# A recommendation tower: fields laid out with the field as the outer index, three single-precision half-tiles, and a first chunk fetched by column halves

### Which function is being tuned?

```python
e = jnp.stack([tbl_f[ids[:, f]] for f in range(32)], axis=1)   # 512 x 32 fields x 32
def cin_layer(h, x, W, b):                                     # W: O x (H*F)
    z = jnp.einsum('bhd,bmd,ohm->bod', h, x, W.reshape(O, H, F))
    return jax.nn.relu(z + b[None, :, None])
z0 = cin_layer(e, e, W0, b0);  h1, direct0 = z0[:, :64], z0[:, 64:]
z1 = cin_layer(h1, e, W1, b1); h2, direct1 = z1[:, :64], z1[:, 64:]
z2 = cin_layer(h2, e, W2, b2)
z = jnp.sum(jnp.concatenate([direct0, direct1, z2], axis=1), axis=-1)
h = jnp.maximum(jnp.concatenate([z, dense_ctx], axis=1) @ W_top1 + b_top1, 0.0)
y = jnp.maximum(h @ W_top2 + b_top2, 0.0) @ W_top3
```

### What was edited?

- Partition p now holds field p // 4 and quarter p % 4 (before: quarter p // 32, field p % 32). The shifted tile t begins at field t instead of 4t + quarter, so one chunk's tiles are consecutive rows of the scratch; `x4` carries the quarter's shift instead. The scratch has 80 rows per chunk (before 64), written by three stores (before two).
- The field pairs at distance 16 are multiplied in tiles of 128 x 512 (before 128 x 256), and the rounded part, its rest and the rest of the weights stand in different partitions of one contraction: two matmuls of 512 columns instead of eight of 256.
- In layer 1's first pair, one half-tile of four goes through the rounded parts (before three), and three go in plain fp32 (before one). The plain ones are issued ahead of the wait for `part_lo`.
- Chunk 0 is gathered, stored and loaded as two halves of 512 columns; its loads are issued by SyncE and ScalarE. Its layer 0 runs half by half, and its layer 1's first two pairs come ahead of layer 0 of chunk 1. Four matmuls on weights (`warm_up`) precede it. The folding of weights is split, so that layer 0 waits for less of it, and the two tensors of ids come in one load.

```diff
+HALVES = (1, 4, 4, 4)
...
+ROWS = 2 * F + F // 2
...
+    scratch = nc.dram_tensor("x_fields", (NCH, ROWS, C), F32).ap()
+    halved = nc.dram_tensor("x_fields_first", (2, ROWS, HC), F32).ap()
...
@@ -86,7 +88,7 @@
         xs_lo = sb("xs_lo", [P, 2, SLO, C])
         xs_hi = sb("xs_hi", [P, SLO, C])
         xq = sb("xq", [P, XQR, Q4])
-        xq16 = sb("xq16", [P, 2, Q4])
+        x16 = sb("x16", [P, 2, HC])
...
-        prod16 = sb("prod16", [P, Q4])
-        round16 = sb("round16", [P, Q4], F32R)
-        parts16 = sb("parts16", [P, Q4], F32R)
+        prod16 = sb("prod16", [P, HC])
+        round16 = sb("round16", [P, HC], F32R)
+        parts16 = sb("parts16", [P, HC], F32R)
...
-        w16_hi = sb("w16_hi", [P, G4, O], F32R)
-        w16_lo = sb("w16_lo", [P, G4, O], F32R)
-        signs = sb("signs", [P, 1 + 2 * G4])
+        w16_signed = sb("w16_signed", [P, 2, O])
+        w16_parts = sb("w16_parts", [P, 2, O], F32R)
+        signs = sb("signs", [P, 1 + 2 * 2 + 1])
...
+        def shifted(c, at, tiles):
+            row = scratch[bass.ds(c, 1), at:at + 1, 0:1]
+            return bass.AP(row.tensor, row.offset, [[C, F], [C, tiles], [1, C]],
+                           runtime_checks=row.runtime_checks)
+        def stored(c):
+            return scratch[bass.ds(c, 1), :, :].rearrange("a m n -> (a m) n")
+        def first_x4(eng, h, loaded):
+            for q in range(G4):
+                at = (F - G4 * q) % F
+                eng.dma_start(x4[q:P:G4, 0, HC * h:HC * h + HC], halved[h, at:at + F, :]).then_inc(loaded, 16)
+        def first_shifted(eng, h, to, at, tiles, loaded):
+            row = halved[h, at:at + 1, 0:1]
+            for q in range(G4):
+                eng.dma_start(to[q:P:G4, :, HC * h:HC * h + HC],
+                              bass.AP(row.tensor, row.offset, [[HC, F], [HC, tiles], [1, HC]])).then_inc(loaded, 16)
+        def first_lo(eng, h, i, loaded):
+            first_shifted(eng, h, xs_lo[:, 0, 2 * i:2 * i + 2, :], 2 * i, 2, loaded)
+        def first_x16(eng):
+            for j, loaded in ((0, s_half_x16), (1, s_x16)):
+                for i in range(2):
+                    at = F // 2 * i
+                    eng.dma_start(x16[j:P:2, i, :], halved[j, at:at + 2 * F, :]).then_inc(loaded, 16)
...
                         out=gathered[:, k, i, :], out_offset=None, in_=table,
                         in_offset=bass.IndirectOffsetOnAxis(ap=rows[:, i:i + 1], axis=0),
-                    ).then_inc(s_gather[k], 16)
+                    ).then_inc(s_gather[k][2 * i // NBQ], 16)
             pool.wait_ge(s_rows, 1)
             for k in range(KC):
...
...
+                    wait_apart(sp, s_gather[k][h], 8 * NBQ * (g + 1))
+                for at, n in ((0, F), (F, F), (2 * F, ROWS - 2 * F)):
+                    sp.dma_start(stored(c)[at:at + n, :].rearrange("l (q n) -> (l q) n", n=Q4),
+                                 gathered[0:G4 * n, k, :, :].rearrange("p i d -> p (i d)")).then_inc(s_store[k % 2], 16)
...
+            def load_x16(c):
...
+                    at = F // 2 * i
+                    sp.dma_start(x16[:, i, :], stored(c)[at:at + 2 * F, :].rearrange("r (j n) -> (r j) n", n=HC)
+                                 ).then_inc(s_x16, 16)
...
-                wait_apart(sp, s_p16, c - 1)
-                load_xq(c, k % 2, F // 2, xq16, s_xq16)
+                wait_apart(sp, s_p16, c)
+                load_x16(c)
...
+            def store_first(h, done):
+                wait_apart(sp, s_gather[0][h], 8 * NBQ)
+                for at, n in ((0, F), (F, F), (2 * F, ROWS - 2 * F)):
+                    sp.dma_start(halved[h, at:at + n, :].rearrange("l (q n) -> (l q) n", n=HC // G4),
+                                 gathered[0:G4 * n, 0, NBQ // 2 * h:NBQ // 2 * h + NBQ // 2, :]
+                                 .rearrange("p i d -> p (i d)")).then_inc(done, 16)
             sp.dma_start(ids_sb[:], ids).then_inc(s_ids, 16)
-            sp.dma_start(first_row_sb[:], first_row).then_inc(s_ids, 16)
-            store(0, 0)
-            for c in range(2):
-                wait_stored(0, c)
-                load_x4(c, c)
-                load_lo(c, c, 0, 2, s_lo_pair0[c])
-                load_lo(c, c, 2, SLO, s_lo[c])
-                if c == 0:
-                    store(0, 1)
-                load_xq(c, c, F // 2, xq16, s_xq16)
-                load_xq(c, c, 0, xq, s_xq)
-            spread_hi(0, 0)
+            store_first(0, s_half_stored)
+            wait_apart(sp, s_half_stored, 48)
+            first_x4(sp, 0, s_half[0])
+            store_first(1, s_store[0])
+            wait_apart(sp, s_store[0], 48)
+            first_x4(sp, 1, s_x4[0])
+            first_lo(sp, 1, 1, s_lo[0])
+            first_shifted(sp, 0, xs_hi[:], SLO, SLO, s_half_hi)
+            first_shifted(sp, 1, xs_hi[:], SLO, SLO, s_hi)
+            store(0, 1)
+            wait_stored(0, 1)
+            load_x4(1, 1)
+            load_lo(1, 1, 0, 2, s_lo_pair0[1])
+            load_lo(1, 1, 2, SLO, s_lo[1])
+            wait_apart(sp, s_p16, 1)
+            load_x16(1)
+            for j in range(4):
+                sp.dma_start(xq[F * j:F * j + F, 0, :],
+                             halved[j // 2, 0:F, Q4 * (j % 2):Q4 * (j % 2) + Q4]).then_inc(s_xq[0], 16)
+            load_xq(1, 1)
             for k in range(2, KC):
                 spread(0, k)
...
@@ -437,14 +500,10 @@
                         last = relu(hid[F * q:F * q + F, s, 1, :], F * ((q + 1) % 2), F)
                     last.then_inc(s_hid, 1)
-                if rounds:
-                    variant_a()
-                    round_part(g, r - 1, 1)
-                    variant_b()
-                else:
-                    variant_b()
-                    variant_a()
+                variant_a()
...
-                if next1:
+                if not before:
+                    round_part(0, 0, 0)
+                    round_part(0, 0, 1)
+                    round_16(0, 1)
+                    round_part(0, 0, 2)
+                    copy_z0(0, 1, 3)
+                elif next1:
                     round_16(g, r + 1)
...
+            act.wait_ge(s_half_stored, 48)
+            first_lo(act, 0, 0, s_half[0])
+            first_lo(act, 0, 1, s_half[1])
+            act.wait_ge(s_store[0], 48)
+            first_lo(act, 1, 0, s_lo_pair0[0])
+            first_x16(act)
...
+            def first_layer0():
+                def product(h, i):
+                    at = slice(HC * h, HC * h + HC)
+                    return dve.tensor_tensor(prod[:, i, :, at], x4[:, 0, at].unsqueeze(1).broadcast_to([P, 2, HC]),
+                                             xs_lo[:, 0, 2 * i:2 * i + 2, at], ALU.mult)
+                dve.wait_ge(s_half[0], 32 * G4)
+                product(0, 0).then_inc(s_half_prod, 1)
+                dve.wait_ge(s_half[1], 16 * G4)
+                product(0, 1).then_inc(s_half_prod, 1)
+                dve.tensor_copy(w1_hi[:], w1b_sb).then_inc(s_fold1, 1)
+                dve.wait_ge(s_fold1, 1)
+                dve.tensor_tensor(w1_lo[:], w1b_sb, w1_hi[:], ALU.subtract).then_inc(s_fold1, 1)
+                dve.wait_ge(s_x4[0], 16 * G4)
+                dve.wait_ge(s_lo_pair0[0], 16 * G4)
+                product(1, 0).then_inc(s_prod, 1)
+                dve.wait_ge(s_lo[0], 16 * G4)
+                product(1, 1).then_inc(s_prod, 1)
+                dve.wait_ge(s_half_x16, 32)
+                dve.wait_ge(s_x16, 32)
+                dve.tensor_tensor(prod16[:], x16[:, 0, :], x16[:, 1, :], ALU.mult).then_inc(s_p16, 1)
             def parts_16(g, r):
...
                         sum_direct(g, r - 1)
                         if r == KC + 1:
                             sum_z2(g, g, 0, P)
-                pair(pairs1(g, r, i), ring1(g, r, i), hid[:, s, 0, :], xs)
+                if before or i > 0:
+                    pair(pairs1(g, r, i), ring1(g, r, i), hid[:, s, 0, :], xs)
                 if i == 1 and not next1:
                     sum_z2(NG - 1, NG - 1, 0, H)
...
@@ -686,12 +782,16 @@
                                   ALU.mult).then_inc(s_spread, 1)
             def stage(g, r):
-                if after(g, r)[1]:
+                before, next1 = after(g, r)
+                if before and next1:
                     layer0(g, r + 1)
                 for i in range(PAIRS1):
+                    if not before and i == PAIRS1 // 2:
+                        layer0(0, 1)
                     layer1(g, r, i)
...
+                if i == ODD:
+                    pe.wait_ge(s_raw, n + 1)
+                    for at in range(halves(i), 4):
+                        product(at // 2, at % 2, w1_odd[:, at // 2, :], raw, i % RAWS)
+                pe.wait_ge(s_part_lo, n + 1)
                 for j in range(2):
                     split = [half for half in range(2) if 2 * j + half < halves(i)]
                     for w, p in ((w1_hi, part_hi), (w1_hi, part_lo), (w1_lo, part_hi)):
                         for half in split:
```

(109 more changed lines are left out.)

100 lines of the change are left out of this document (45 added, 55 removed).

### What does the profiler show before the change?

The page is one execution under the profiler, slowest core; times in us unless marked ns, Lnnn a source line. Parts: engine busy times, 40 slices in busy tenths (PEclk is TensorE's granted clock), DMA queues, the critical chain, the costliest instruction groups (busy, mean ns, idle before and its releaser), DMA issues.

```text
span 618.0 us, 6218 instructions
## 1 busy us (share of the span) xinstructions
PE 572.2 (93%) x1904; PEld 322.1 (52%) x1904; DVE 531.0 (86%) x300; ACT 290.3 (47%) x244; POOL 225.7 (37%) x135
## 2 busy tenths in 40 slices
PE   0066999999999999999999999999999999999998
PEld 0033555556555555555555555555555555555457
DVE  0426999999999999999999999999999999999620
ACT  0024637272645536373727355462737273644321
POOL 5774888877453718182634445000000000000000
PEclk9997999999999999999999999999999999999996
DMA  6879794949495976959495949678694939315000
GB/s 202 177 167 211 161 205 120 208 117 203 106 210 118 194 154 146 202 118 203 107 204 113 206 95 199 146 170 169 132 201 107 206 81 205 71 33 104 0 0 1
DMA packets 39584, 89.22 MB, mean 144 GB/s; under 512 B 9584, under 2 KB 20208, under 8 KB 39568
## 3 DMA queue, kind: packets, MB, share of 16 engines
q1 hardware_dynamic: 32816, 83.98, 64.2%
q0 software_dynamic: 4096, 2.11, 2.1%
q10 hardware_dynamic: 2656, 2.94, 1.6%
HBM read 84.79 MB, written 4.20 MB: 144 GB/s over the span
## 4 chain that ended last, share of the span: by engine, by line
PE 66%; DVE 11%; issue 8%; ACT 7%; DMA 3%; POOL 2%; SPq 2%; DVEq 0%; ACTq 0%
PE z_ps L709 37%; PE z_ps L718 21%; DVE raw L624 5%; DVE prod L571 5%; ACT part_hi L415 3%; ACT hid L429 3%; POOL gathered L287 2%; PE z_ps L745 2%; DMA gathered<-in_table,rows_sb 1%; DMA xq<-x_fields 1%; PE z_ps L825 1%; SPq L343 1%; PE q_ps L758 1%; PE z0b_ps L835 1%; SPq L337 1%
## 5 line engine op out<-in xcount | busy, mean ns | idle before, releaser
L709 PE MATMUL z_ps<-prod,w_sb 128*128 128x512 f32 x752 | 339.3, 597 | 34.8 <-DVE prod L571 34.5
L709 PEld LDWEIGHTS z_ps<-prod,w_sb 128*128 128x128 f32 x752 | 141.8, 191 | 193.8 <-issue 182.8
L287 POOL DMA_INDIRECT gathered<-in_table,rows_now x96 | 185.0, 1927 | 123.4 <-DMA x_fields<-gathered 94.0
L415 ACT ACTIVATE part_hi<-raw 128x1536 fp32r<-128x1536 f32 (+1 forms) x64 | 115.7, 1808 | 79.1 <-DVE raw L624 78.7
L649 DVE TENSOR_TENSOR part_lo<-raw,part_hi 128x1536 fp32r<-128x1536 f32 (+1 forms) x64 | 137.8, 2153 | 12.1 <-ACT part_hi L415 11.1
L429 ACT ACTIVATE hid<-z_ps,bias_sb 32x1024 f32<-32x1024 f32 (+1 forms) x90 | 99.6, 1106 | 56.3 <-PE z_ps L745 55.1
L718 PE MATMUL z_ps<-part_hi,w_hi 128*128 128x512 f32 x240 | 99.0, 488 | 0.0
L571 DVE TENSOR_TENSOR prod<-x,xs_lo 128x2048 f32<-128x2048 f32 x32 | 72.0, 2284 | 22.3 <-DMA xs_lo<-x_fields 22.3
L718 PE MATMUL z_ps<-part_hi,w_lo 128*128 128x512 f32 x240 | 76.7, 395 | 0.0
L718 PE MATMUL z_ps<-part_lo,w_hi 128*128 128x512 f32 x240 | 76.7, 395 | 0.0
L624 DVE TENSOR_TENSOR raw<-hid,xs_hi 128x2048 f32<-128x2048 f32 x32 | 73.1, 2283 | 0.0
(11 more groups left out here) (69 smaller groups left out, 210.1 us busy)
## 6 DMA issues: line engine op xcount, KB each, us to landing
xs_hi<-x_fields SPq DMA_DIRECT2D x64, 512.0 KB, 8.8
xs_lo<-x_fields SPq DMA_DIRECT2D x56, 512.0 KB, 8.7
x<-x_fields SPq DMA_DIRECT2D x64, 128.0 KB, 2.7
x_fields<-gathered SPq DMA_DIRECT2D x32, 128.0 KB, 10.1
xs_lo<-x_fields SPq DMA_DIRECT2D x16, 256.0 KB, 7.2
xq<-x_fields SPq DMA_DIRECT2D x128, 32.0 KB, 9.8
gathered<-in_table,rows_now POOLq DMA_INDIRECT x96, 7.5
w_sb<-in_w ACTq DMA_DIRECT2D x1, 512.0 KB, 4.7
```

What stands on the lines that cost most here:

```text
L287: pool.indirect_dma_start(out=gathered[:, k, i, :], out_offset=None, in_=table, in_offset=bass.IndirectOffsetOnAxis(ap=rows[:, i:i + 1], a ...
L415: nc.scalar.activation(flat(part_hi, i % SRING, i), flat(raw, i % RAWS, i), ACT.Copy).then_inc(s_part_hi, 1)
L709: last = pe.matmul(out[:, half, :], weights[j], prod[:, at, j, HC * half:HC * half + HC], start=start and j == 0, stop=stop and j == 1)
```

### How fast was the old version?

| | |
|---|---|
| time, median of 3 runs | 618.7 us (618.12 to 619.89) |
| the profiled execution's own time | 619.77 us |
| its span in the profile | 618.0 us |
| TensorE busy | 572.2 us, 93% |
| VectorE busy | 531.0 us, 86% |
| ScalarE busy | 290.3 us, 47% |
| GpSimd busy | 225.7 us, 37% |
| DMA moved | 89.22 MB, mean 144 GB/s |
| chain that ended last, by engine | TensorE 66%, VectorE 11%, issue 8%, ScalarE 7%, DMA 3% |

### What happened to the run time?

New time over old: 0.9754, so faster.

The changed kernel takes 603.55 us in the median (601.58 to 604.80, 4 runs), against 618.41 us for the kernel before. The ratio is 0.9754, with an interval of 0.9718 to 0.9790. The profiled execution took 604.58 us with a span of 602.8 us.

What follows compares the result with a forecast made beforehand. The prediction took TensorE to bound the middle, with VectorE close behind. From 618.7 us it took 8 for the middle and 12 for the start, giving about 598.5 us, range 590 to 608.

Steps and rivals of the forecast that it cites:

- 8 us for the middle: Middle chunks: TensorE and VectorE work shrink together by about 0.5 us per chunk, so 16 chunks give about 8 us.
- 12 us for the start: Start: half of chunk 0 stored about 5 us earlier, layer 1 filling the wait for chunk 1; counted as 12 us.
- TensorE has the last word and VectorE is close behind, so a change must relieve both.: Middle: TensorE busy 452.54 of 454 us, VectorE 434.83; the change was said to relieve both, by little.
- The distance-16 matmuls shrink from 1.35 to 0.47 us, a gain of 0.88 per chunk.: Middle, TensorE: eight 256-column matmuls hold 1.35 us; two new ones should take about 0.47, gaining 0.88 us per chunk.
- Two plain products for six fp32r ones cost 0.39 us.: Layer 1's first pair, TensorE: six fp32r products (1.41 us) become two plain ones at 0.90 each, losing 0.39 us.
- VectorE loses about 0.5 us per chunk too.: Middle, VectorE: 1024 columns of `part_lo` go, 512 in `prod16` and `parts16` come, at 1.1 ns each: about -0.5 us.
- Net -0.5 us per chunk.: Middle, TensorE: the distance-16 gain of 0.88 us less the half-tiles' loss of 0.39, per chunk.
- Layer 0 of the first chunk ends near 34 us instead of 42, and layer 1 then fills the wait for chunk 1 with two pairs, 13 us.: Start: first layer 0 done near 34 us, not 42; two pairs, about 13 us of TensorE work, fill chunk 1's wait.
- DMA is busy at 212 GB/s, so chunk 1 will not arrive earlier.: Start: DMA at 212 GB/s between 40 and 60 us, chunk 0's upper tiles ahead; chunk 1 no earlier, so 12 us counted.
- The way to the slower side, transfers landing too late,: Every chunk: more DMA traffic, late transfers stall 2 us per chunk, costing 32 us, about 630 us; slower given 0.04.

### Why was the prediction right, and where its steps were off?

The forecast was 598.5 us (its terms add up to 598.7) with a range of 590 to 608; 603.55 us lies inside. The direction and both places were right. Both terms were too large: 8 us for the middle, where 5.5 came (6.0 with the end), and 12 us for the start, where 9.2 came in the profiled executions. In part the nearness of the start is luck: the forecast gave the 12 us to the earlier fetch and the new order, and in the traces these carry 4.1 of the 9.2; 3.1 come from the new layout, to which it gave nothing, and 2.0 from the rest of the change.

**The main cause.** Gains at two places add up. First, the start: with chunk 0's fetch by halves and the new order both undone, the kernel took 610.59 us, 7.0 more than the changed one. Second, the middle: with the wide distance-16 tiles and the three plain half-tiles (and the small edits of folding, ids, warm-up and the third store), in the old layout and with the old fetch and order, it took 611.98 us against 617.25 before, 5.3 less; from chunk 2 to chunk 15 it was 433.54 us against 438.20, 4.7 less. The new layout makes up the remaining 2 to 3 us. Each of the three steps was run; how they share the gain is less sure. The spans of the profiled executions give 3.7 us to fetch and order, 4.0 to the layout and 7.5 to the rest, and executions of one kernel differ by 3 us.

**"TensorE has the last word and VectorE is close behind, so a change must relieve both."** Right, and it is the core of the middle. Wide tiles without the half-tiles overload VectorE: with three half-tiles split, the changed kernel took 615.22 us, VectorE was busy for 362.20 of 370 us, and a middle chunk cost 33.9 us (441.23/13), more than the 33.7 of the kernel before. Half-tiles without wide tiles only load TensorE: 618.04 us against 617.25. Together, a chunk takes 33.3 us (432.66/13).

**"The distance-16 matmuls shrink from 1.35 to 0.47 us, a gain of 0.88 per chunk."** This step failed by a factor of almost two: from start to next start they went from 1.35 to 0.86 us, a gain of 0.49. The old figure was read as the span from the first record's start to the next group's start. But the first fp32r record after plain fp32 products starts while the last of those still runs. In the kernel before:

```profile
323.02 7.03 PE L709 MATMUL z_ps<-prod,w_sb 128*128 128x512 f32 x16
```

These sixteen plain records go 0.43 us apart, so they hold the engine until 323.02 + 16 x 0.43 = 329.9, while the distance-16 records begin at 329.49. So 0.4 us of the 1.35 belonged to the product ahead, and the new group has the same 0.4 in front of it. A duration between two starts was compared with a duration within a steady run.

**"Two plain products for six fp32r ones cost 0.39 us."** Right: the first pair went from 6.38 to 6.76 us.

**"VectorE loses about 0.5 us per chunk too."** Right: it was busy for 358.52 of 370 us at 33.7 us per chunk, and for 357.48 at 33.3, which is 32.7 and 32.2 us.

**"Net -0.5 us per chunk."** Nearly right (-0.43 from the marks), by another way. Worked out from the matmul records of ten chunks of each kernel between 130 and 500 us, the mean time from one group's start to the next, in us (pairs of layer 1; in some chunks the second and the fourth hold other work too):

```
                       distance 16  pair 1  pair 2  pair 3  pair 4  layer 0    sum
before                        1.35    6.39    6.62    6.42    6.52     6.47  33.77
before, 3 plain tiles         1.35    6.70    6.63    6.23    6.47     6.47  33.84
changed, 3 split tiles        0.92    6.42    6.60    7.06    6.53     6.47  33.98
changed                       0.92    6.76    6.59    6.19    6.43     6.46  33.35
```

The distance-16 group takes 0.86 us in eight of the ten chunks of the changed kernel and 1.13 in two. The two groups that the forecast counted got only 0.06 us shorter together (0.44 less, 0.38 more). The larger part of the gain is waits: before, TensorE stood still behind its third pair in every second chunk (in one, VectorE's product ended at 316.62 and the fourth pair began at 316.67, 6.48 us after the third), and the plain half-tiles end that (6.42 to 6.23). Wide tiles without them make it worse (7.06). Some 0.1 us is pace: fp32r products start 0.46 us per two where they started 0.47 apart. That faster pace appears in each run with wide tiles, in the old layout too, and not with the half-tiles alone; why is open.

**"Layer 0 of the first chunk ends near 34 us instead of 42, and layer 1 then fills the wait for chunk 1 with two pairs, 13 us."** Too much on both counts. Its last matmuls start at 36.67, first of all because the second half's products wait for loads. Its eight records there also took 6.70 us, 0.84 each, at half the clock, but that cost little: with the halves and the old order the eight took 5.35 us, and the last matmuls began at 36.03. Then ScalarE's copies and rounding stand in the way: TensorE waits 4.78 us for the first product and 1.03 us for the second pair's. One pair, not two, went into the wait: by the landing records of the loads chunk 1's first tiles were there at 49.0 us, and the second pair began only at 52.62.

**"DMA is busy at 212 GB/s, so chunk 1 will not arrive earlier."** It did not, but the reason was wrong. DMA moved 259 GB/s between 20 and 40 us (before 181). With the old fetch and order and the new layout, chunk 1's first product began at 43.52, as its tiles landed; with the old layout too it began at 46.21, in the kernel before at 48.09 (first the row of the kernel before, then that of the old layout):

```profile
48.09 2.29 DVE L571 TENSOR_TENSOR prod<-x,xs_lo 128x2048 f32<-128x2048 f32 x1 [7.36 <-DMA xs_lo<-x_fields]
...
46.21 2.29 DVE L617 TENSOR_TENSOR prod<-x,xs_lo 128x2048 f32<-128x2048 f32 x1 [7.54 <-DMA xs_lo<-x_fields]
```

In the changed kernel these tiles landed at 49.0 us, because chunk 0's upper tiles go ahead of them. The layout, which the forecast priced at nothing, made the loads so quick that chunk 1 still came only 1 us later than before.

**The way to the slower side, transfers landing too late,** did not come: DMA moves more, yet its share in the middle fell from 0.69 to 0.47, and TensorE waits for no product between 130 and 500 us.

**How the parts of the start go together.** By halves alone, the first chunk was ready 3.7 us earlier (36.03 against 39.78), and TensorE then waited 8.5 instead of 5.2 us for chunk 1: 609.23 us. The order alone gave 607.66. With neither it took 610.59. Each shortens one of two waits in a row, and only both together give 603.55.

### What carries over to other kernels?

Where two engines are both nearly full, look for pairs of edits that load one and relieve the other in turn: here each tile change alone gave nothing or a loss in the middle, and the kernel with both was 5.3 us faster. Price a group of pipelined matmuls by the start-to-start pace of its records, and subtract the head of the first record that overlaps the work in front of it. And ask of a change of layout what it does to the transfers, also where DMA does not seem to bind.

### What did the runs show of the hardware that was not expected?

**Where a transfer's partitions lie.** Each tile load writes 32 partitions. In the old layout they are neighbours, in the new one every fourth of 128. Worked out from the packet records of the two traces that differ in the layout alone, packets of 4096 bytes took 310 ns on average in the old one and 208 ns in the new, 13 and 20 bytes per ns on one DMA engine; packets of 16384 bytes, which only the new layout has, run at 21. So the larger packets are not the reason; the spread of the partitions is the likely one. The weights' loads point the same way: they write all 128 partitions in both kernels, and their packets of 4096 bytes took 198 ns in the one with the old layout and 206 in the other. But they run before 14 us, the load on the queues differs, and spread and load were not run apart. The Trainium skill, "SBUF — State Buffer", section "Door 1: The DMA port swizzle", says that bits 2 to 4 and 6 of the partition's number choose one of 16 ports, so that partitions 0 to 31 reach only 8. By that rule every fourth partition of 128 reaches all 16. The trace agrees in direction, with a factor of 1.5 (310/208) rather than 2.

**The clock at the start.** Four warm-up matmuls on TensorE, eight records from 14.58 us on, did not hold the clock. The next two groups of four records took 1.96 and 1.99 us, at full pace; but after a gap of 3.67 us, eight records at 30.53 took 6.70 us. The granted clock is 0.83 of 2.4 GHz on average both from 20 to 40 and from 40 to 60 us; read in stretches of 2 us it is 0.50, which is 1.2 GHz, from 30 to 36 and from 40 to 42 us on, where TensorE had stood idle before. The kernel before reads 0.83 in one such stretch of 20 us, from 40 to 60. Yet its first records, from 31.36 to 36.6, go 0.85 us apart where the later ones go 0.43, in a stretch where the column reads 1.00: at the very start that reading is no proof of full pace. The Trainium skill, "TensorE: Matmul & The Clock Gate", section "What's actually happening", calls the slow level the default that activity lifts; these rows agree. It also goes with the spread of the runs: the four of the changed kernel took 601.58, 602.52, 604.58 and 604.80 us at a mean granted clock of 0.989, 0.986, 0.981 and 0.981.
